# A transformer's first attention phase: ScalarE's Ln and Exp seed the inverse roots of its head, statistics in three groups, V's first squares on GpSimd

**Profiler page.** One profiled execution on the slowest core, in us unless ns is written; L12 is line 12 of the kernel. 1 busy time (PEld: TensorE's weight loads), 2 busy tenths in 40 slices (PEclk: granted clock), 3 DMA queues, 4 the chain that ended last, 5 costly groups with the idle time before them and its releaser, 6 DMA issues.

```text
span 401.9 us, 6774 instructions
## 1 busy us (share of the span) xinstructions
PE 342.4 (85%) x2390; PEld 212.6 (53%) x2390; DVE 283.1 (70%) x669; ACT 231.0 (57%) x412; POOL 175.5 (44%) x318
## 2 busy tenths in 40 slices
PE   7689996999999999998789899797896588999910
PEld 3245554475665756556466665364643353788710
DVE  4897585868959687686967476989957965455524
ACT  2958786849668494873455436869736630344400
POOL 4002728265372735998452302400019104777750
PEclk9989999999999999999999999999978865999975
DMA  8500000502205050140000003900010002265337
GB/s 225 140 2 1 2 0 2 108 2 65 44 3 105 2 108 0 34 75 2 2 0 2 0 2 93 347 4 0 0 58 0 0 1 80 82 161 155 99 119 240
DMA packets 24100, 23.74 MB, mean 59 GB/s; under 512 B 3201, under 2 KB 20290, under 8 KB 23810
## 3 DMA queue, kind: packets, MB, share of 16 engines
q1 hardware_dynamic: 20994, 18.49, 17.6%
q0 software_dynamic: 1440, 2.97, 2.8%
q10 hardware_dynamic: 1632, 1.84, 1.3%
HBM read 17.70 MB, written 5.67 MB: 58 GB/s over the span
## 4 chain that ended last, share of the span: by engine, by line
PE 57%; DVE 21%; ACT 11%; DMA 4%; issue 4%; POOL 2%; POOLq 0%; ACTq 0%; DVEq 0%
PE at_av L276 8%; PE at_misc L225 7%; PE at_misc L303 7%; PE at_sim L259 6%; DVE at_attn L642 5%; PE mo_y L2090 4%; PE mo_h L2072 3%; PE at_misc L240 3%; ACT at_attn L489 3%; DVE at_v_raw L633 2%; DMA at_sel_f<-in_sel 2%; DVE at_ob L653 2%; PE at_misc L220 2%; DVE at_z L625 2%; PE mi_yf L1123 1%
## 5 line engine op out<-in xcount | busy, mean ns | idle before, releaser
L642 DVE TENSOR_TENSOR at_attn<-at_sim,at_attn 128x1024 f32<-128x1024 f32 x64 | 75.3, 1217 | 25.4 <-ACT at_attn L489 25.0
L489 ACT ACTIVATE at_attn<-at_sim 128x1024 f32<-128x1024 f32 x64 | 62.7, 1045 | 38.8 <-PE at_sim L259 38.8
L818 POOL TENSOR_TENSOR at_osq<-at_ob 128x512 f32<-128x512 f32 x32 | 38.1, 1201 | 62.3 <-ACT at_ob L497 62.2
L276 PE MATMUL at_av<-at_attn,at_v_raw 128*64 128x256 f32 x512 | 62.3, 386 | 0.7 <-DVE at_v_raw L633 0.7
L276 PEld LDWEIGHTS at_av<-at_attn,at_v_raw 128*64 128x64 f32 x512 | 33.9, 137 | 25.3 <-issue 7.8
L259 PE MATMUL at_sim<-at_q,at_k 32*128 32x256 f32 x512 | 39.1, 401 | 4.0 <-DVE at_attn L642 2.2
L2129 ACT ACTIVATE mo_hT<-mo_h,mo_b 128x320 f32<-128x320 f32 x32 | 16.2, 527 | 32.2 <-PE mo_h L2072 18.7
L259 PEld LDWEIGHTS at_sim<-at_q,at_k 32*128 32x128 f32 x512 | 24.4, 184 | 17.3 <-DVE at_attn L642 8.4
L225 PE MATMUL at_misc<-at_w_kv,at_xnT 128*128 128x512 f32 x64 | 32.1, 619 | 0.1
L303 PE MATMUL at_misc<-at_w_out,at_ob 128*128 128x128 f32 x256 | 30.4, 277 | 1.7 <-DVE at_ob L653 1.7
L303 PEld LDWEIGHTS at_misc<-at_w_out,at_ob 128*128 128x128 f32 x256 | 29.3, 192 | 3.9 <-issue 3.9
(11 more groups left out here) (315 smaller groups left out, 703.3 us busy)
## 6 DMA issues: line engine op xcount, KB each, us to landing
at_spread_f<-at_f_dram SPq DMA_DIRECT2D x10, 512.0 KB, 6.3
mo_w<-in_L_ffn_w SPq DMA_DIRECT2D x16, 256.0 KB, 3.8
mo_answers<-mo_zero SPq DMA_DIRECT2D x2, 1024.0 KB, 8.5
mo_got<-mo_answers SPq DMA_DIRECT2D x6, 256.0 KB, 4.2
mo_rows<-ro_rows SPq DMA_DIRECT2D x4, 276.0 KB, 2.6
at_w_kv<-in_L_attn_Wkv ACTq DMA_DIRECT2D x1, 640.0 KB, 4.7
x_res<-in_L_attn_tokens SPq DMA_DIRECT2D x2, 256.0 KB, 6.4
at_w_out<-in_L_attn_Wout SPq DMA_DIRECT2D x1, 512.0 KB, 9.4
```

Source lines behind the costliest of these rows:

```text
L276: last = mm(av[e * DV:(e + 1) * DV, half * T:(half + 1) * T], v_raw[b % 2][:, j, h * DV:(h + 1) * DV], attn[(2 * Q + half) % 4][:, e, j, : ...
L489: nc.scalar.activation(attn[n % 4][:, :, :, :].rearrange("p e j t -> p e (j t)"), sim[half][:, :, :], ACT.Relu).then_inc(relu_ready, 1)
L642: v.tensor_tensor(r, sim[half][:, :, :], r, ALU.mult).then_inc(attn_ready, 1)
L818: g.tensor_tensor(osq[b % 2][:, 2 * n:2 * n + 2, :], o, o, ALU.mult).then_inc(osq_ready, 1)
```

**Old kernel.**

| what | value |
|---|---|
| time, median of 3 runs | 406.88 us (404.28 to 407.77) |
| the profiled execution's own time | 403.66 us |
| its span in the trace | 401.9 us |
| busy over the span: TensorE, VectorE, ScalarE, GpSimd | 85%, 70%, 57%, 44% |
| busy from 16 to 24 us: TensorE, VectorE, ScalarE | 5.46, 7.26, 5.46 of 8 us |
| busy from 75 to 100 us: TensorE, VectorE, ScalarE | 24.56, 19.17, 18.07 of 25 us |
| DMA engines busy, 0 to 8 and 8 to 16 us | 0.76, 1.00 |
| mean of one square of a 128x512 V tile on ScalarE (32 in all) | 628 ns |
| last landing of the three constants that ScalarE's first q copy waits for | 9.82 us |

**Computes.**

```python
def _layernorm(x, axis=-1, eps=1e-05):
    m = jnp.mean(x, axis=axis, keepdims=True)
    v = jnp.var(x, axis=axis, keepdims=True)
    return (x - m) / jnp.sqrt(v + eps)

# block 1, called with _layernorm(x)
    q, k, v = (l2norm(q), l2norm(k), l2norm(v))
    sim = jnp.einsum('bhid,bhjd->bhij', q, k)
    attn = jnp.square(jax.nn.relu(sim))
    out = jnp.einsum('bhij,bhjd->bhid', attn, v)
    out = tanh_norm(out)
...
    return out @ Wout

x = x + _L0_attn_ref(_layernorm(x, axis=-1), L0_attn_Wq, L0_attn_Wkv, L0_attn_Wout)
x = x + _L0_ffn_ref(_layernorm(x, axis=-1), ...)   # gated feed-forward
x = x + _L1_attn_ref(_layernorm(x, axis=-1), ...)  # a recurrent time mix
x = x + _L1_ffn_ref(_layernorm(x, axis=-1), ...)   # routed experts
```

**Change tried.** Three places of the head that invert roots now take a seed from ScalarE, exp(-0.5 ln(x)), and make a single Newton step on VectorE. For this ScalarE loads the table with both Ln and Exp at the start, and loads the former table in slot 1. The statistics of x come in three groups (2, 4 and 10 tiles), and the last group's roots are finished in slot 0. The squares of the first V tile (two halves of 512) are made by GpSimd from the copy in SBUF. The first quad's relu and square are each cut into two halves with other work between. The load of `sel` moves from GpSimd's queue to SyncE's, behind `w_out`, and ScalarE's first q copy no longer waits for it. TensorE's warm-up matmuls on zeros (`fill`) are 6 of 256 columns in place of 3 of 512, and 11 more stand at four places. Not shown: the seeds' three semaphores are shared with a later phase, whose waits are raised by the head's 4 seeds.

```diff
@@ -122,6 +122,7 @@
         ln_a = sb("ln_a", [P, TILES])
+        x_seed, eps = sb("x_seed", [P, TILES]), sb("eps", [P, 1])
         xn = sb("xn", [P, TPB, P])
@@ -155,10 +156,14 @@
         X_PARTS = (0, TPB), (TPB, 3 * TPB), (3 * TPB, 5 * TPB), (5 * TPB, TILES)
+        X_GROUPS = (0, TPB), (TPB, 3 * TPB), (3 * TPB, TILES)
+        X_SEED, Z_SEED = (1, 2, 4), 3
+        V0_SQUARES = 2
         x_loaded = [sem(f"x_loaded{i}") for i in range(len(X_PARTS))]
...
         ident_loaded, picks_loaded, consts_ready = sem("ident_loaded"), sem("picks_loaded"), sem("consts_ready")
+        var_ready, log_var, seed_ready = ahead.var_ready, ahead.log_var, ahead.seed_ready
         xn_ready, tx_done, xT_ready = sem("xn_ready"), sem("tx_done"), sem("xT_ready")
@@ -200,6 +205,7 @@
             sp.dma_start(w_out[:, :, :], Wout.rearrange("(s p) n -> p s n", p=P)).then_inc(w_out_loaded, 16)
+            sp.dma_start(sel_f32[:, :, :], sel_in).then_inc(w_out_loaded, 16)
             load_next(sp)
@@ -229,7 +235,7 @@
                 if out_of is not None:
-                    pe.wait_ge(osq_ready, QUADS * (out_of + 1))
+                    pe.wait_ge(osq_ready, QUADS * (out_of + 1) + V0_SQUARES)
                     turns += (0, 1)
@@ -366,18 +372,24 @@
+            def fill(n):
+
+                for _ in range(n):
+                    mm(av[:, 0:T], idle[:, 0:P], idle[:, 0:T], start=True, stop=True)
+
             pe.wait_ge(consts_ready, 1)
-            for _ in range(3):
-                mm(av[:, :], idle[:, 0:P], idle[:, :], start=True, stop=True)
+            fill(6)
             pe.wait_ge(ident_loaded, 16)
             transpose_x(0, m0)
+            fill(1)
             pe.wait_ge(w_qk_ready, GROUPS_QK)
...
             project_v(0, 0, m0)
-            pe.wait_ge(picks_loaded, 48)
+            fill(3)
+            pe.wait_ge(picks_loaded, 32)
             norms(None, 0, m1)
@@ -388,13 +400,15 @@
             transpose_x(1, m0)
+            fill(3)
             pe.wait_ge(ns_read, 1)
...
             project_qk(1, 1, m2)
+            fill(4)
             pe.wait_ge(qk_ready, 4)
-            pe.wait_ge(consts_ready, 5)
-            pe.wait_ge(w_out_loaded, 16)
+            pe.wait_ge(consts_ready, 6)
+            pe.wait_ge(w_out_loaded, 32)
             for b in range(BATCH):
@@ -448,7 +462,25 @@
             act.dma_start(w_kv[:, :], Wkv).then_inc(w_kv_loaded, 16)
-            nc.scalar.preload_act_table_set("exp_and_others")
+            nc.scalar.preload_act_table_set("natural_log_exp_and_others")
+
+            def x_seeds(n):
+
+                first, end = X_GROUPS[n]
+                act.wait_ge(var_ready, n + 1)
+                if n == 0:
+                    act.wait_ge(consts_ready, 2)
+                nc.scalar.activation(ln_var[:, first:end], mv[:, first:end, 1], ACT.Ln, bias=eps[:, :]).then_inc(log_var, 1)
+                act.wait_ge(log_var, X_SEED[n])
+                nc.scalar.activation(x_seed[:, first:end], ln_var[:, first:end], ACT.Exp, scale=-0.5).then_inc(seed_ready, 1)
+
+            def first_seeds():
+
+                at = slice(QK.start, VS.stop)
+                act.wait_ge(var_ready, len(X_GROUPS) + 1)
+                nc.scalar.activation(za[:, at], zx[:, at], ACT.Ln).then_inc(log_var, 1)
+                act.wait_ge(log_var, Z_SEED)
+                nc.scalar.activation(zy[:, at], za[:, at], ACT.Exp, scale=-0.5).then_inc(seed_ready, 1)
@@ -463,8 +495,10 @@
                 t, half = j // 2, slice(j % 2 * 512, (j % 2 + 1) * 512)
-                nc.scalar.copy(v_raw[b % 2][:, t, half], bank[:, :])
-                nc.scalar.activation(sq_v[:, t, half], bank[:, :], ACT.Square).then_inc(v_ready, 1)
+                copied = nc.scalar.copy(v_raw[b % 2][:, t, half], bank[:, :])
+                if b or t:
+                    copied = nc.scalar.activation(sq_v[:, t, half], bank[:, :], ACT.Square)
+                copied.then_inc(v_ready, 1)
@@ -480,8 +514,8 @@
-            def relu(Q):
-                for half in range(2):
+            def relu(Q, halves_of=range(2)):
+                for half in halves_of:
                     n = 2 * Q + half
@@ -527,6 +561,8 @@
                 attend(4 * b + 1)
+                if b == 1:
+                    nc.scalar.preload_act_table_set("exp_and_others")
                 copy_norms(b + 2, m1)
@@ -545,12 +581,15 @@
                 act.wait_ge(loaded, 16)
+                if s:
+                    x_seeds(0)
                 columns = w[:, :].rearrange("p (g e h d) -> p g h e d", e=2, h=4, d=width)
...
             copy_xT(0, m0)
-            act.wait_ge(picks_loaded, 48)
+            x_seeds(1)
+            act.wait_ge(picks_loaded, 32)
             keep_qk(0, 0, m1)
@@ -558,8 +597,11 @@
             copy_v(0, 3, m2)
-            relu(0)
+            relu(0, (0,))
             copy_xT(1, m0)
+            first_seeds()
+            x_seeds(2)
+            relu(0, (1,))
             keep_qk(1, 0, m1)
@@ -618,7 +660,10 @@
             def reduce_v(b, t):
-                dve.wait_ge(v_ready, 4 * b + 2 * t + 2)
+                if b or t:
+                    dve.wait_ge(v_ready, 4 * b + 2 * t + 2)
+                else:
+                    dve.wait_ge(osq_ready, V0_SQUARES)
                 if b:
@@ -633,9 +678,9 @@
-            def square(Q):
-
-                for half in range(2):
+            def square(Q, halves_of=range(2)):
+
+                for half in halves_of:
                     n = 2 * Q + half
@@ -675,6 +720,8 @@
                     normalize_x(b + 2)
+                if b == 0:
+                    x_deviations(2)
                 late = old and b - 2 >= LATE
@@ -719,8 +766,9 @@
-            def x_stats(first, end):
-
+            def x_stats(n):
+
+                first, end = X_GROUPS[n]
                 for t in range(first, end):
@@ -728,21 +776,32 @@
                 for t in range(first, end):
-                    link.done(v.bn_aggr(mv[:, t, :], stats[:, t, :]))
-                link.wait()
-                var, r = ln_var[:, first:end], rstd[:, first:end]
-                link(v.tensor_scalar(var, mv[:, first:end, 1], LN_EPS, None, ALU.add))
-                rsqrt(nc, link, r, var, ln_a[:, first:end], r.bitcast(I32), var.bitcast(I32))
+                    last = v.bn_aggr(mv[:, t, :], stats[:, t, :])
+                    if t < end - 1:
+                        link.done(last)
+                last.then_inc(var_ready, 1)
+
+            def x_deviations(n):
+
+                first, end = X_GROUPS[n]
+                var, r, a, y = mv[:, first:end, 1], rstd[:, first:end], ln_a[:, first:end], x_seed[:, first:end]
+                dve.wait_ge(seed_ready, X_SEED[n])
+                link(v.scalar_tensor_tensor(a, var, LN_EPS, y, ALU.add, ALU.mult))
+                link(v.scalar_tensor_tensor(a, a, -0.5, y, ALU.mult, ALU.mult))
+                link(v.scalar_tensor_tensor(r, a, 1.5, y, ALU.add, ALU.mult))
+
+            def first_floors():
+
+                dve.wait_ge(vsum_ready, 2)
+                dve.wait_ge(ns_read, 1)
+                at = slice(QK.start, VS.stop)
+                v.tensor_scalar(zx[:, at], z[:, at], NORM_FLOOR, None, ALU.max).then_inc(var_ready, 1)
...
-                dve.wait_ge(vsum_ready, 2)
                 at = slice(QK.start, VS.stop)
-                x, y, a = zx[:, at], zy[:, at], za[:, at]
-                link.wait()
-                dve.wait_ge(ns_read, 1)
-                link(v.tensor_scalar(x, z[:, at], NORM_FLOOR, None, ALU.max))
-                rsqrt(nc, link, y, x, a, y.bitcast(I32), x.bitcast(I32))
+                dve.wait_ge(seed_ready, Z_SEED)
+                rsqrt_step(nc, link, zy[:, at], zx[:, at], za[:, at])
                 r = r_qk[0]
@@ -750,15 +809,18 @@
-            x_stats(0, TPB)
-            normalize_x(0)
-            x_stats(TPB, TILES)
-            normalize_x(1)
+            for n in range(2):
+                x_stats(n)
+                x_deviations(n)
+                normalize_x(n)
+            x_stats(2)
             read_norms(1, None, 0, m1)
             reduce_v(0, 1)
+            first_floors()
+            square(0, (0,))
             first_factors()
-            square(0)
+            square(0, (1,))
             scale_v(0, 0)
@@ -799,15 +861,21 @@
             g.memset(idle[:, :], 0.0).then_inc(consts_ready, 1)
-            for dst, src in ((halves[:, :], halves_in), (pick[:, :, :], pick_in), (sel_f32[:, :, :], sel_in)):
+            g.memset(eps[:, :], LN_EPS).then_inc(consts_ready, 1)
+            for dst, src in ((halves[:, :], halves_in), (pick[:, :, :], pick_in)):
                 pool.dma_start(dst, src).then_inc(picks_loaded, 16)
...
             pool.wait_ge(ident_loaded, 16)
+            pool.wait_ge(xn_ready, 2)
             g.tensor_copy(ident16[:, :], ident[:, :]).then_inc(consts_ready, 1)
             link(g.memset(sel[:, :, :], 0.0))
-            pool.wait_ge(picks_loaded, 48)
```

(23 more changed lines are left out.)

**After the run.** Change in run time: -0.66%.

| | before | after |
|---|---|---|
| time, median of 12 runs each | 406.73 us (403.41 to 409.85) | 402.37 us (400.75 to 404.39) |
| ratio, with its 95% interval | | 0.9934 (0.9906 to 0.9962) |
| profiled execution: its span | 401.9 us | 399.6 us |
| mean granted clock of the profiled execution | 0.938 | 0.948 |

The medians differ by 4.4 us and the ratio says 2.7 us; the ratio is formed without the executions that lie more than 1.5% above the fastest of their kernel, of which only the kernel before had some.

The account below looks back on a forecast made before the run. Only the head changes, bounded by ScalarE's and TensorE's chain to quad 1's scores: about 2.5 us earlier, about 0.4 us given back at the second table load, net 2.2 us. 406.88 - 2.2 = 404.7; predicted 404.6 us, range 401.8 to 407.2.

Parts of the forecast that it names:

- VectorE's chain: Head, from the norms' floor to the scaling of V: V scaled about 3.5 us earlier, ahead of the other chain.
- The step that named the deciding chain: Head, start of quad 1's scores: of two chains ending there, the one over ScalarE and TensorE ends last and decides.
- ScalarE's and TensorE's chain: Head, up to the scores of quad 1 at 25.32 us: net about 2.5 us earlier.
- The first q copy, which no longer waits for a constant: ScalarE in the head: the copy had waited 1.48 us for a constant; dropping that wait counted as 0.6 us gained.
- The delay of about 0.3 us by the seed: Head, batch 0's projection: the seed delays it by about 0.3 us, already taken off in the first q copy's 0.6 us.
- V's two squares moved to GpSimd: ScalarE in the head: two squares of V leave its queue, 1.0 us gained.
- The clock at batch 1's projection: TensorE in the head: filling matmuls and earlier normalized x restore most of 3.32 us against batch 0's 1.97; 1.3 us gained.
- The step and the products: VectorE in the head: these need about 1.5 us of the 3.95 us from the floor to the squares.
- The half square: VectorE in the head: made during the seeds, with the shorter statistics it gives 1.0 to 1.5 us more.
- the shorter statistics: VectorE in the head: together with the half square made during the seeds, 1.0 to 1.5 us more gained.
- The four small operations on ScalarE: ScalarE's chain in the head: they cost 0.8 us, partly inside its waits.
- The second table load: Slot 1, ahead of the copy of the norms: load of 1.28 us, 0.7 us idle there, about 0.4 us given back.

**Why the prediction was right in its number and wrong in several steps.**

The forecast was 404.6 us with a range of 401.8 to 407.2, from 2.2 us less time. Measured were 402.37 us and a ratio of 0.9934, which is 2.7 us less. The time fell into the range, and the change came out within 1%. The sum behind it does not hold in its terms.

**The main cause is the seed for the norms of batch 0, on VectorE's chain.** The 96 norms are floored by one VectorE operation and then inverted; the head ends where TensorE starts the first V projection of slot 0. From the one to the other it was 9.37 us before and 7.81 us after. With only those roots put back on VectorE in the changed kernel it was 9.37 us again. That is 1.56 of the 1.62 us that the head became shorter, from 28.49 to 26.87 us. Every kernel with the seed and the divided first relu had exactly 7.81 us there, whatever the clock had done ahead of it. Before, before with the filling matmuls, and the changed kernel with the roots back had 9.37 or 9.38 us, although batch 1's projection, which lies in that stretch, ran at half clock in the first of them and at full clock in the two others. (Two further traces of before had 10.94 and 10.99 us, with the first quad's values at half clock.)

The seed needed ScalarE's chain to be shorter too, and no run has it by itself. An estimate from the rows: in after the head ends 2.95 us behind the start of quad 1's scores (23.92 to 26.87 us). In before these scores started at 25.32 us, held by ScalarE's last square of k, so the seed alone could have brought the end of that head from 28.49 to 28.27 us at best. Where batch 1's projection runs at full clock it could be more: with the filling matmuls alone that square ended at 24.14 us and the head at 28.60, which leaves up to 1.4 us.

**The step that named the deciding chain failed, by a narrow margin.** The prediction said that ScalarE's and TensorE's chain (q and k of batch 1, then the scores of quad 1) ended last and that VectorE's would be safely ahead of it. In before VectorE's ended last, by the 0.2 us of that estimate. With the filling matmuls alone, the first chain became 0.77 us shorter (scores at 24.55 us in place of 25.32) and the first V projection of slot 0 came at 28.60 us, 0.1 us *later*. The row to read was the start of quad 0's values, not of quad 1's scores: TensorE waited 0.40 us ahead of it for V's scaling on VectorE. The rows of before:

```profile
25.35 2.35 DVE L633 TENSOR_TENSOR at_v_raw<-at_v_raw,at_key_factor 128x1024 f32<-128x1024 f32 x2
...
26.61 1.49 PEld L276 LDWEIGHTS at_av<-at_attn,at_v_raw 128*64 128x64 f32 x16 [0.40 <-DVE at_v_raw L633]
```

In after ScalarE's chain does end last, as forecast: VectorE scales V from 22.92 us, 2.43 us earlier (3.5 were forecast), and the values start right behind the scores, which wait 1.12 us for ScalarE's last square of k and start at 23.92. But this chain gained 1.40 us where 2.5 were forecast. It now starts from VectorE: ScalarE waits 0.35 us for the floored norms, begins their seed at 19.31 us and has no further idle time until that square ends at 23.86.

**The terms of that sum, one by one.**
- The first q copy, which no longer waits for a constant: 0.6 us forecast; it came 0.18 us later (10.03 us in place of 9.85). The constant had landed at 9.82 us. In after the copy waits for the projection alone and starts 1.19 us behind the projection's start; counted from 8.51 us that would be 9.70 us in before, so the constant cost about 0.15 us (an estimate from these rows). The forecast set the end of the part of the projection that the copy needs about 0.8 us too early. The delay of about 0.3 us by the seed was forecast rightly: the first seed stands on ScalarE behind the wait for the k and v weights, which landed just ahead of 5.98 us, VectorE had its statistics at 4.5 us and waited 2.0 us, so x was normalized from 7.13 us in place of 6.80.
- V's two squares moved to GpSimd: 1.0 us forecast. With them back on ScalarE the stretch from batch 0's projection to the floor was 10.47 us against 10.22, so 0.25 us. ScalarE was idle 0.66 and 0.49 us in just those places, waiting for TensorE's projections of V; the idle time in front of the next copy is to be taken off before work that leaves an engine is counted.
- The clock at batch 1's projection: 1.3 us forecast, and 1.36 measured on that operation (3.32 to 1.96 us). With the filling matmuls alone ScalarE's last square of k ended 1.12 us earlier (24.14 us in place of 25.26), so this is most of the 1.40 us of its chain. That the change did it is not shown: the projection also ran at full clock (1.97 us) in the changed kernel without the filling matmuls and in two further traces of before. The first trace of before was one in which the clock happened to fall there.
- VectorE's chain: 3.5 us forecast, 2.43 measured. The step and the products took 1.46 us (20.32 to 21.78 us), as forecast, but VectorE had to wait for the seed until 20.32 us. The half square only fills that time, and the shorter statistics left the floor where it was (19.12 and 19.06 us).
- The four small operations on ScalarE: 0.8 us forecast, partly hidden; they take 0.9 us of its time between 19.31 and 20.25 us, in full on the chain that ends last in after.
- Not in the sum for ScalarE's chain: with the first relu cut in two, batch 1's transposed x is copied 1.1 us earlier (18.56 us in place of 19.64), and VectorE has a square to make while the seeds are made. Undivided, the stretch from floor to V projection was 8.22 us in place of 7.81.
- The second table load: 0.4 us forecast, 0.25 us measured. The lead was 1.62 us at the values of the first six quads and 1.37 us at the next. The Trainium skill, page "ScalarE: Activation LUTs", section "What ACT_TABLE_LOAD costs", gives about 1283 ns for the load and about 1380 ns for a drain with it. The trace agrees on the load (1.28 us, at 53.56 us); ScalarE's previous copy ended at 53.55 us and its next began at 54.86, so that no drain beyond the load shows between them here.

**Where the rest comes from.** The head's lead less the table load is 1.4 us; measured are 2.7 us by the ratio (1.5 to 3.8) and 4.4 us by the medians. That the forecast of 2.2 us came near is luck: its terms for the constant and for V's squares are 0.15 and 0.25 us in place of 0.6 and 1.0, and about half of what was measured came from the clock elsewhere.

For each execution the time at half clock is 2 x (1 - its mean granted clock) x its time. A fit with one slope for 89 executions of six kernels, each with its own offset, gives 0.37 us for each us at half clock. At equal clock the changed kernel is then 1.1 us faster than before (0.8 us either way), which agrees with the 1.4 us of the traces. By the same fit the changed kernel with the norms' roots back is 1.1 us slower than before, and before with the filling matmuls alone is 1.0 us slower. The remaining difference goes with the clock: 56.0 us at half clock on the mean of 35 executions of before and 46.3 of 12 after, 9.7 x 0.37 = 3.6 us. Over the 14 fastest of the 35 it is 50.2 us, and 3.9 x 0.37 = 1.4 us; with the head's 1.4 that is the size that the ratio gives.

What lowers the time at half clock is open. Two further traces of before, at 407.9 and 409.7 us, had a granted clock of 0.66 and 0.69 from 5 to 15 us and 0.83 from 25 to 35 us, and reached the first V projection of slot 0 at 32.64 and 32.82 us; a second trace of after, at 404.1 us, had 0.83 and 1.00 and reached it at 28.12. So the head can lose time to the clock, but these two took longer than before's median, and how much of this the other executions had is not shown. The kernel before with the filling matmuls alone came with 44.5 us at half clock and a median of 402.99 us against 407.84, though its head is no shorter; this agrees with the fills keeping TensorE's clock up. But the changed kernel without fills had 48.2 us, nearer to after than to before, so the fills are not shown to be what does it. The ratios to before of the four edited kernels (before with the filling matmuls; the changed kernel without them, with the norms' roots back, with the first relu undivided) are 0.9985 to 1.0018, with intervals from 0.993 to 1.008, and tell none of them from before or from one another. The changed kernel itself was timed on another occasion than they were, so a difference between the occasions is not excluded.

**What to carry to other kernels.**

When two chains meet at the start of a steady state, look for the instruction that waits for both, and undo one chain at a time on the chip; a gain on one alone is worth no more than the margin by which the other is ahead, here about 0.2 us in the first trace. A chain of small dependent operations (here eleven of 0.2 to 0.3 us) is cheap to replace by a seed from another engine, if that engine is free then (its time may end up on the chain that decides next), and if the waiting engine is given an independent piece of work for the gap. Work taken off an engine counts only beyond the idle time that stood in front of its next instruction. Time the part that was changed by a marker behind it in the trace when the whole varies more than the effect does.

**What the runs showed of the hardware.**

The granted clock of TensorE, at one of two levels (2.4 GHz, or 1.2 GHz for a share of 0.5), falls at different places in executions of one and the same kernel. The kernel before took 401.1 to 411.2 us in 35 executions on one chip with mean clocks from 0.945 down to 0.921, and its time and half-clock time go together with a correlation of 0.93. That spread is larger than the whole effect of the change. In the head it fell where TensorE stood idle, but not each time it did. Ahead of batch 0's transposes it was idle 2.50 us in a second trace of before, and the projection behind them took 3.75 us in place of 1.97; 2.32 us in a second trace of after (2.83 us); 1.59 us with the norms' roots back on VectorE (3.65 us); 1.34 us without the fills (2.92 us). With the fills alone it was idle 1.44 us in the same place, and the projection took 1.97 us, at full clock. Ahead of batch 1's projection the kernel before was idle 2.01 us in three traces; the projection took 3.32 us in one and 1.97 us in two. The same idle of 2.45 us at about 67 us left the clock at full in the first trace of before and not in the first of after (0.72 from 66 to 72 us, which cost 1.6 us, the whole lead of 1.4 us and 0.26 us more). The Trainium skill, page "TensorE: Matmul & The Clock Gate", section "What's actually happening", says that activity releases the throttle and that the window in which it is watched is free-running and doesn't reset when a kernel starts; the traces agree, in that the same idle time did and did not cost the clock.
